# A mixture-of-experts stage whose up product writes its result turned, from weights that VectorE copies to a fixed buffer

## The edit

The up product swaps its operands: the expert's weights become the loaded (stationary) side and the slot's turned rows the moving side, so its result comes out with the hidden features on partitions. The turn of the hidden rows, VectorE's copy ahead of it, its tile and its two semaphores go. The weights' side is read from a fixed tile, of which there are two: VectorE loads the expert's number into a register of its own and copies that expert's 128 x 512 elements there for each slot. ScalarE reads the up result from m_pA and m_pB in turn. The pipeline on TensorE gets one step shorter, and it turns x one slot ahead instead of two.

```diff
@@ VectorE @@
+            def load_expert(i):
+                return dve.value_load(ids[0:1, i:i + 1], min_val=0, max_val=E - 1)
+
+            def weights_copied(i, e):
+
+                if i >= 2:
+                    dve.wait_ge(sg.s_su, i - 1)
+                CP(ws[i % 2][:, :, :], wi[:, bass.ds(e, 1), :, :].rearrange("p o c n -> p (o c) n")
+                   ).then_inc(sg.s_ws, 1)
+
             def x_out(i):
                 dve.wait_ge(sg.s_sx, i + 1)
-                if i >= 2:
-                    dve.wait_ge(sg.s_su, i - 1)
                 CP(xs[i % 2][:, :, :].rearrange("p c t -> p (c t)"), pX[:, 0:C]).then_inc(sg.s_sxo, 1)
-
-            def h_out(i):
-                dve.wait_ge(sg.s_su, i + 1)
-                if i >= 2:
-                    dve.wait_ge(sg.s_st, i - 1)
-                CP(hs[i % 2][:, :], pA[:, 0:C]).then_inc(sg.s_suo, 1)
...
-            x_out(0)
-            x_out(1)
+            dve.wait_ge(sg.s_ids, 1)
+            expert = load_expert(0)
             for i in range(SLOTS):
-                if i + 2 < SLOTS:
-                    x_out(i + 2)
-                h_out(i)
+                weights_copied(i, expert)
+                if i + 1 < SLOTS:
+                    expert = load_expert(i + 1)
+                x_out(i)
                 if i < len(GROUPS):
                     y_rows(i)
@@ ScalarE @@
             def h_hidden(i):
...
-                sc.wait_ge(sg.s_st, i + 1)
+                sc.wait_ge(sg.s_su, i + 1)
...
-                    last = A(hT[i % 2][:, c, :], pB[:, c * P:(c + 1) * P], ACT.Gelu_apprx_tanh,
+                    last = A(hT[i % 2][:, c, :], (pA, pB)[i % 2][:, c * P:(c + 1) * P], ACT.Gelu_apprx_tanh,
@@ TensorE @@
-            def up_slot(i, e):
+            def up_slot(i):
                 pe.wait_ge(sg.s_sxo, i + 1)
-                if i >= 1:
-                    pe.wait_ge(sg.s_suo, i)
-                for c in range(CT):
-                    last = mm(pA[:, 0:C], xs[i % 2][:, c, :], of_expert(wi, e, c), start=(c == 0), stop=(c == CT - 1))
+                pe.wait_ge(sg.s_ws, i + 1)
+                if i >= 2:
+                    pe.wait_ge(sg.s_sto, i - 1)
+                for f in range(CT):
+                    for c in range(CT):
+                        last = mm((pA, pB)[i % 2][:, f * P:(f + 1) * P], ws[i % 2][:, c, f * P:(f + 1) * P],
+                                  xs[i % 2][:, c, :], start=(c == 0), stop=(c == CT - 1))
                 last.then_inc(sg.s_su, 1)
-
-            def turn_hidden(i):
-                pe.wait_ge(sg.s_suo, i + 1)
-                if i >= 1:
-                    pe.wait_ge(sg.s_sto, i)
-                for c in range(CT):
-                    last = tr(pB[:, c * P:(c + 1) * P], hs[i % 2][:, c * P:(c + 1) * P], ident[:, :])
-                last.then_inc(sg.s_st, 1)
...
             turn_slot(0)
-            turn_slot(1)
-            for i in range(SLOTS + 2):
-                if i + 2 < SLOTS:
-                    turn_slot(i + 2)
+            for i in range(SLOTS + 1):
+                if i + 1 < SLOTS:
+                    turn_slot(i + 1)
                 if i < SLOTS:
-                    up_slot(i, expert[i])
-                if i + 1 < SLOTS:
-                    expert[i + 1] = load_expert(i + 1)
-                if 1 <= i <= SLOTS:
-                    turn_hidden(i - 1)
-                if i >= 2:
-                    down_slot(i - 2, expert[i - 2])
+                    up_slot(i)
+                if i >= 1:
+                    down_slot(i - 1, expert[i - 1])
+                if 1 <= i < SLOTS:
+                    expert[i] = load_expert(i)
```

More of the change, by code:

```diff
@@ L360, in __init__ @@
         self.s_sxo = sem("m_slot_xT_ready")
-        self.s_st = sem("m_slot_hT_in_psum")
-        self.s_suo = sem("m_slot_h_ready")
+        self.s_ws = sem("m_slot_weights_copied")
         self.s_comb = sem("m_combined_half")
@@ L2160, in back @@
         xs = [sb(f"m_slot_xT{i}", [P, CT, P]) for i in range(2)]
-        hs = [sb(f"m_slot_h{i}", [P, C]) for i in range(2)]
+        ws = [sb(f"m_slot_weights{i}", [P, CT, C]) for i in range(2)]
         hT = [sb(f"m_slot_hT{i}", [P, CT, P]) for i in range(2)]
```

## The computation

```python
logits = x2 @ router_w
probs = jax.nn.softmax(logits, axis=-1)
top_p, top_e = jax.lax.top_k(probs, K)
...
for e in range(E):
    m = (se == e)[:, None]
    h = h + jnp.where(m, jax.nn.gelu(xd @ w_in[e] + b_in[e]), 0.0)
...
for e in range(E):
    m = (se == e)[:, None]
    y = y + jnp.where(m, h @ w_out[e] + b_out[e], 0.0)
y = y * sp[:, None]
out = jnp.zeros((T, Dm), x.dtype).at[st].add(y)
```

## Where the time went without the edit

| | |
|---|---|
| time, median of 3 | 605.59 us |
| profiled execution, its own time | 606.53 us |
| its span on the slowest core (core 1) | 604.7 us |
| spans of the 8 cores | 594.5 to 604.7 us |
| TensorE busy | 492.1 us (81%) |
| VectorE busy | 350.4 us (58%) |
| ScalarE busy | 202.0 us (33%) |
| slot stretch, from the first up product to the last down product, core 1 | 534.5 to 585.75 us |

### Profiler output for the unedited kernel

How to read it: one execution, slowest core, us unless ns; L and a number is a source line. 1 busy time by engine, 2 the same in 40 slices (tenths; PEclk the granted TensorE clock), 3 DMA queues, 4 the chain that set the end, 5 groups by cost and what they waited for, 6 DMA issues and landing times. The chain is left out here.

```text
span 604.7 us, 9045 instructions; the slowest of 8 cores (594.5 to 604.7 us)
## 1 busy us (share of the span) xinstructions
PE 492.1 (81%) x3498; PEld 355.7 (59%) x3498; DVE 350.4 (58%) x783; ACT 202.0 (33%) x357; POOL 200.6 (33%) x233
## 2 busy tenths in 40 slices
PE   9999978989987987877773668849888859689994
PEld 7776655656665755655542225437676748568773
DVE  6253576854898277748889476814444645144315
ACT  0025324411622251243593587610011213114340
POOL 0200100308042601504278999921000125804240
PEclk9998899989999869987956888969995966899997
DMA  6602001000000000000053437042370001421115
GB/s 165 157 1 54 1 1 53 2 1 18 2 1 18 1 0 2 18 1 17 36 105 71 108 105 166 3 112 63 109 224 0 3 0 63 136 82 57 41 62 173
DMA packets 57530, 33.75 MB, mean 56 GB/s; under 512 B 39647, under 2 KB 53873, under 8 KB 57425
## 3 DMA queue, kind: packets, MB, share of 16 engines
q1 hardware_dynamic: 55780, 29.05, 18.2%
q0 software_dynamic: 1488, 4.08, 1.9%
q10 hardware_dynamic: 221, 0.06, 0.1%
HBM read 22.28 MB, written 12.88 MB: 58 GB/s over the span
## 5 line engine op out<-in xcount | busy, mean ns | idle before, releaser
L58 POOL TENSOR_TENSOR idle_pool<-idle_pool 1x1 f32<-1x1 f32 x14 | 4.8, 343 | 203.8 <-DVE ln_mv L875 202.2
L909 DVE TENSOR_TENSOR att<-p_ab,causal 128x768 f32<-128x768 f32 x32 | 30.5, 952 | 30.9 <-PE p_ab L1291 30.7
L1291 PE MATMUL p_ab<-feats 64*128 64x256 f32 (+1 forms) x256 | 31.1, 363 | 7.1 <-DVE att L909 7.1
L1291 PEld LDWEIGHTS p_ab<-feats 64*128 64x128 f32 x256 | 23.1, 195 | 18.7 <-DVE att L909 9.4
L2230 POOL DMA_INDIRECT scr_rows_of_tokens<-m_y_of_slot,m_y_row_of x19 | 18.3, 963 | 41.8 <-ACT m_y_of_slot L2460 41.8
L1226 PE MATMUL p_c<-idle_pe 128*128 128x256 f32 x120 | 30.2, 393 | 0.0
L1131 ACT ACTIVATE fsq<-p_ab,sqscale 128x1024 f32<-128x1024 f32 x16 | 17.8, 1114 | 34.9 <-PE p_ab L1272 34.9
L1939 PE MATMUL p_d<-head_then_expert_weights,qkv_of_images 128*128 128x512 f32 x36 | 23.5, 738 | 5.5 <-ACT qk_causal_then_lead_in L1839 5.3
L1832 ACT ACTIVATE head_then_expert_weights<-qkv_of_images,head_sum 128x256 f32<-128x256 f32 x64 | 26.3, 496 | 0.0
L1226 PE MATMUL p_ab<-idle_pe 128*128 128x256 f32 x96 | 26.0, 434 | 0.0
L1425 PE MATMUL p_pair<-xT,w 128*128 128x256 f32 x96 | 24.6, 410 | 0.9 <-ACT xT L1192 0.7
(11 more groups left out here) (355 smaller groups left out, 1242.2 us busy)
## 6 DMA issues: line engine op xcount, KB each, us to landing
head_then_expert_weights<-in_w_in SPq DMA_DIRECT2D x1, 2048.0 KB, 12.1
head_then_expert_weights<-in_w_dn SPq DMA_DIRECT2D x1, 2048.0 KB, 18.0
xin<-in_x SPq DMA_DIRECT2D x12, 132.0 KB
xin<-in_x SPq DMA_DIRECT2D x24, 65.0 KB
scr_rows_of_slots<-scr_rows_of_slots SPq DMA_DIRECT2D x3, 516.0 KB, 8.9
scr_lanes_k<-d_kk_of_chunks SPq DMA_DIRECT2D x3, 512.0 KB, 2.6
f_slots_then_y_of_images<-scr_rows_of_tokens SPq DMA_DIRECT2D x3, 512.0 KB, 4.8
f_slots_then_y_of_images<-scr_rows_of_slots SPq DMA_DIRECT2D x2, 645.0 KB, 10.1
```

The source lines that it names most:

```text
L909: nc.vector.tensor_tensor(att[:, w % 2, :, :], psc[:, :, 0:T + P], causal[:, :].unsqueeze(1).to_broadcast([P, 2, T + P]), ALU.mult).then_i ...
L1291: last = mm(psc[:, i, cols], feats[rows, 1, PAIR_OF[w], keys], feats[rows, 0, PAIR_OF[w], queries], start=True, stop=True)
```

## Timing with the edit

New time over old: 0.9891, so faster.

The kernel after the change takes 598.78 us, median of 19 runs, against 605.87 us before (19 runs). The ratio is 0.9891 with a 95% interval of 0.987 to 0.9912, that is 6.6 us less (5.3 to 7.9). It compares only executions in which both halves of the chip kept the same clock, so it is not the quotient of the two medians. The profiled execution took 598.9 us, its slowest core is again core 1 with a span of 597.1 us (604.7 before).

The account below looks back on a forecast made before the run. TensorE was taken to bound the slot stretch: eighteen periods gave 3.8 us and the drain 1.9, together 5.7, minus 1.3 for VectorE's new work, about 4.4 us gained. Forecast 601.2 us, range 597.5 to 605.5.

Parts of the forecast that it names:

- That TensorE bounds the stretch, and all of the gain arrives: Slots, 534 to 585 us: TensorE busy 48.6 of 51 us, waits run through it to the end, about 4.4 us gained.
- The up product's price: TensorE's up product in the slots: eight instructions about 0.112 us apart, so it stays at 0.90 us.
- The drain: 1.9 us: From last up product to end of last down product: one stage less, 5.5 us falls to 3.6, saving 1.9.
- Eighteen periods of 0.21 us: TensorE's slots: without the hidden rows' 0.22 us turn, a slot falls from 2.23-2.24 to about 2.03; eighteen give 3.8 us.
- One to 1.5 us taken back for VectorE's new work: First five slots' row arithmetic, and first up product waiting behind number's load and weight copy: 1 to 1.5 us lost.
- The opposite case: Number's load blocks VectorE over 1.5 us a slot; period 2.7, 9 us more, 614 us; slower by over 1%: 0.11.

## Afterwards

### Why the prediction was right in the direction and range, and too small in size

Forecast were 601.2 us, 4.4 us less than before, in a range of 597.5 to 605.5. Measured were 598.78 us, 6.6 us less by the ratio. The likeliest outcome, within 1% of before, had a chance of 0.62, and faster by over 1% had 0.27. The measured gain is 1.1%, with an interval of 0.9 to 1.3%, so it lies at the edge of the two and the favoured one is not borne out.

The main cause: TensorE set the pace of the 19 slots, and the change took the turn of the hidden rows off it, with a pipeline step and a wait that hung on VectorE. The slot stretch went from 50.9 to 43.9 us, 7.0 less:

| part | ahead of the last up product, us | behind it, us | all, us | shown by |
|---|---|---|---|---|
| TensorE's work of the turns | 3.8 | 0.2 | 4.0 | two such turns a slot added to the changed kernel: 43.9 to 47.9 |
| one pipeline step less | -0.7 | 1.8 | 1.1 | on top of that, the down product one step later: 47.9 to 49.0 |
| waits for VectorE's round trip | 1.9 | 0.0 | 1.9 | the rest, 49.0 to 50.9; a third tile for x in the kernel before took 1.8 off it |
| all | 5.0 | 2.0 | 7.0 | |

The forecast's 4.4 us and the stretch's 7.0 are 2.6 apart: 1.3 from time taken back for VectorE that was never lost, 1.2 from the slots' periods, 0.1 from the drain (the time behind the last up product). All three err to the same side, and the range was wide enough to hold them.

Point by point:

- **That TensorE bounds the stretch, and all of the gain arrives.** Right. It was 95% busy there before (48.6 of 51 us), two turns a slot added to the changed kernel cost almost their whole price (4.0 of 19 x 0.22 = 4.2), and the slowest core's span fell by 7.6 us.
- **The up product's price, read from another product of the same shape as 0.90 us.** Right: 0.89. That the product stays at its price was not quite so: the old form's 0.91 held a gap, and in the kernel before with a third tile for x, where the gap is gone, it takes 0.86. So the swap costs 0.03 us a slot, an estimate of 0.6 in 19; the 1.9 us of the waits are what is left after it. Eight weight loads of 0.19 us each, 1.5 us together, did not slow the eight matmuls, which take 0.89, so the loads ran under the matmuls ahead of them. The Trainium skill says so in "TensorE: Matmul & The Clock Gate", section "Step-by-step: what each phase is for", where weight loads are pulled ahead of matmuls in flight; the trace agrees.
- **The drain: 1.9 us.** Right, 2.0 (4.6 to 2.6 us behind the last up matmul). It is not the worth of the shorter pipeline, though: that takes 0.7 us back ahead of the last up product, where one more down product now has to be done.
- **Eighteen periods of 0.21 us, together 3.8 us.** Here the prediction failed. The turns' work is worth 3.8 us there, as forecast, but up to the last up matmul the gain was 5.0 us: waits worth 1.9 went as well, less the 0.7 just named. The step took for the gain of a slot only the removed turn, and kept idle time in its own figure for the slot after (2.03 us; it came to 1.97, as both products had been read with gaps in them). It also read the fill of the pipeline as unchanged. Before, the first three up products stood 2.14 and 2.23 us apart for 1.1 to 1.3 us of TensorE's work, and plain slots had up to 0.1 us of gap each, because VectorE's copy of x into one of two tiles stood behind the up product that read that tile. After the change the first two stand 1.50 us apart, and the plain slots have no gap. By the code VectorE waited there, in the step of an up product, for that same product, and waits now, ahead of the weights' copy, for the product of the step before. With a third tile for x in the kernel before, and nothing else changed, these waits shrank or went and the stretch fell from 50.9 to 49.1 us.
- **One to 1.5 us taken back for VectorE's new work.** This term was wrong too. The load of the number was the unknown and took 0.19 us. With it in the way, x's copy starts 0.67 us after the weights' copy, and in steps where VectorE had other work ahead of them 0.34, so it adds at most 0.33 us to VectorE's stream. The copy of 128 x 512 took 0.43 us at the start and up to 0.63 later, and the first up product started 2.5 us after the last dense add began, against 2.6 before. With the copy made twice the plain slot stayed at 1.98 us, so one copy is hidden. The margin is not wide everywhere, though: that kernel's stretch was 2.2 us longer than the changed one's, from steps where VectorE also does other arithmetic.
- **The opposite case**, a load that blocks VectorE for over 1.5 us a slot and makes the kernel 614 us, did not come about: the load adds 0.33 us at most, less than a quarter of that.

On the copy's price the Trainium skill, in "VectorE: DVE Perf Modes", sections "The perf-mode tier table" and "Why PSUM operands drop a tier", has a float32 copy within SBUF run at twice the rate of one that reads PSUM. The trace agrees in direction: 0.43 us for 128 x 512 from SBUF, 0.68 for the same size from PSUM, which is 1.6 times as long. Later in the stretch copies of 0.62 us stand beside those of 0.43. Over the eight cores there are 56 such long ones among 152, and every one starts some 0.56 us after GpSimd has begun one of its scatters of rows, each 0.96 us long:

```profile
545.80 0.96 POOL L2229 DMA_INDIRECT scr_rows_of_tokens<-m_y_of_slot,m_y_row_of  x1 [1.02 <-ACT m_y_of_slot L2462]
...
546.36 0.62 DVE L2385 COPY m_slot_weights<-head_then_expert_weights 128x512 f32 x1 [0.58 <-issue]
```

Of the other 96 copies, 0.42 or 0.43 us long, eight stand so, each beside the first scatter of its core, which takes 1.09 us. That the scatter lengthens the copy is likely by this, but was not tested.

The whole time moved by about as much as the stretch: 7.0 us lie within the interval of 5.3 to 7.9 around its 6.6.

### What to carry to other kernels

When a stage leaves a pipeline on the busiest engine, count three things: its work, the fill and drain of its step, and the waits that its buffers tie to other engines. The drain alone misstates a step's worth: here it gained 1.8 us behind the last product and lost 0.7 ahead of it. The waits are found by asking, for each copy into one of two tiles, which product must end first; a third tile tests it in one run. Before pricing a swap of operands, look in the same trace for a product of the new shape: one row gave the up product to 0.01 us.

### What the runs showed of the hardware

At the start of the slots TensorE's granted clock sometimes falls to its lower level, 1.2 instead of 2.4 GHz, for some microseconds. In the changed kernel it happened on cores 2 and 3. There the first turn is followed by a wait for VectorE of 2.09 us, where before two waits of 1.17 and 0.61 us had a turn between them. TensorE on core 3 after the change, and busy times by window with the granted clock (PEclk):

```profile
528.80 0.38 PE L2559 MATMUL m_pX<-ident,f_slots_then_y_of_images 128*128 128x128 f32 x2
531.27 0.66 PE L2559 MATMUL m_pX<-ident,f_slots_then_y_of_images 128*128 128x128 f32 x2 [2.09 <-DVE m_slot_xT L2390]
531.73 1.91 PE L2569 MATMUL m_pA<-m_slot_xT,m_slot_weights 128*128 128x128 f32 x8
```

```profile
core 3: us, PE busy (x) PEld busy (x) DVE busy (x) ACT busy (x) POOL busy (x), PEclk, DMA share, GB/s
...
532.00:533.00 1.00, 1.00 (x6) 1.00 (x6) 0.73 (x4) 0.00 (x0) 0.00 (x0) 0.50 0.00 0
533.00:536.00 3.00, 3.00 (x18) 2.85 (x18) 1.77 (x7) 1.25 (x4) 0.00 (x0) 0.73 0.00 0
```

The eight matmuls of the first up product take 1.91 us instead of 1.06, and the stretch on that core is 45.0 us instead of 43.9; on core 2 it is 45.7. In the profiles of the five kernels with the changed order (the changed one and its four variants) 6 of 40 cores had a longer stretch of this kind, 0.7 to 1.8 us above that kernel's other cores, which agree among themselves. Of the 16 cores in the profiles of the kernel before and of the one with only the number's load moved, none had. With three tiles for x one of eight did, after a wait of 2.14 us for a DMA. The record does not prove that the longer wait brings the fall, since most cores with it kept the full clock. Core 1, the slowest of the changed kernel's profile, kept the full clock there.
